# Last layer of a four-layer graph kernel: Exps gathered for four pairs, Squares one by one, eight Gaussian buffers, adj rows asked for five pairs ahead

**Trace summary.** The page is one execution under the profiler, slowest core; times in us unless marked ns, Lnnn a source line. Parts: engine busy times, 40 slices in busy tenths (PEclk is TensorE's granted clock), DMA queues, the critical chain, the costliest instruction groups (busy, mean ns, idle before and its releaser), DMA issues. The chain is left out here.

```text
span 4112.3 us, 67128 instructions
## 1 busy us (share of the span) xinstructions
PE 3791.4 (92%) x26016; PEld 2888.1 (70%) x26016; DVE 2875.4 (70%) x3867; ACT 3116.6 (76%) x3673; POOL 154.5 (4%) x261
## 2 busy tenths in 40 slices
PE   6688887679999999999999999999999999999996
PEld 5477775557777776777777777777777776777774
DVE  4234447967777777777777777777777777777778
ACT  3233334368888888888898889888889988888993
POOL 2110001610000000000000000000000000000000
PEclk9895556889999999999999999999999999999998
DMA  9300000389999999999989999999998899999882
GB/s 296 129 1 1 1 1 1 78 234 257 249 257 261 249 250 245 259 255 251 261 261 259 253 253 259 256 261 259 259 260 262 262 249 244 251 255 259 263 263 81
DMA packets 208857, 874.17 MB, mean 213 GB/s; under 512 B 45344, under 2 KB 61856, under 8 KB 142880
## 3 DMA queue, kind: packets, MB, share of 16 engines
q1 hardware_dynamic: 207952, 868.30, 76.0%
q10 hardware_dynamic: 592, 1.58, 0.1%
HBM read 855.12 MB, written 48.23 MB: 220 GB/s over the span
## 5 line engine op out<-in xcount | busy, mean ns | idle before, releaser
L907 PEld LDWEIGHTS l_ps_y<-big 128*128 128x128 f32 x16384 | 1868.4, 192 | 195.8 <-issue 195.8
L907 PE MATMUL l_ps_y<-big 128*128 128x128 f32 x16384 | 1966.1, 278 | 0.6 <-DVE big L979 0.6
L979 DVE SCALAR_TENSOR_TENSOR big<-big,adj_t 128x1024 f32<-128x1024 f32 x1024 | 1246.2, 1217 | 464.7 <-ACT big L947 464.7
L968 DVE TENSOR_TENSOR big<-l_ps_rf,wt 128x1024 f32<-128x1024 f32 x1024 | 1248.7, 1219 | 287.5 <-PE l_ps_rf L895 284.2
L947 ACT ACTIVATE big<-l_ps_v,col 128x1024 f32<-128x1024 f32 x1024 | 1085.1, 1110 | 233.2 <-PE l_ps_v L882 230.2
L882 PE MATMUL l_ps_v<-big,w 64*128 64x512 f32 x4096 | 975.9, 596 | 53.5 <-ACT big L947 36.8
L934 ACT ACTIVATE big<-big,col 128x1024 f32<-128x1024 f32 x512 | 574.0, 1146 | 157.2 <-DMA big<-e_rows_dram 156.2
L882 PEld LDWEIGHTS l_ps_v<-big,w 64*128 64x128 f32 x4096 | 386.2, 189 | 334.2 <-issue 250.4
L938 ACT ACTIVATE big<-big 128x1024 f32<-128x1024 f32 x512 | 513.0, 1049 | 2.9
L895 PE MATMUL l_ps_rf<-big,pick 64*128 64x512 bf16 x2048 | 395.8, 383 | 30.2 <-DVE big L968 29.6
L895 PEld LDWEIGHTS l_ps_rf<-big,pick 64*128 64x128 bf16 x2048 | 102.0, 93 | 362.8 <-DVE big L968 211.2
(11 more groups left out here) (110 smaller groups left out, 2113.8 us busy)
## 6 DMA issues: line engine op xcount, KB each, us to landing
adj_t<-a_rows_dram SPq DMA_DIRECT2D x512, 1024.0 KB, 11.8
big<-e_rows_dram SPq DMA_DIRECT2D x512, 512.0 KB, 8.6
e_rows_dram<-in_adjt_dram SPq DMA_DIRECT2D x64, 512.0 KB, 15.6
adj_parts_dram<-l3p_cut SPq DMA_DIRECT2D x96, 64.0 KB, 1.8
big<-adj_parts_dram SPq DMA_DIRECT2D x256, 24.0 KB
a_rows_dram<-big SPq DMA_DIRECT2D x32, 128.0 KB, 1.9
out_dram<-x_all SPq DMA_DIRECT2D x16, 256.0 KB, 2.4
wt<-in_weights_dram ACTq DMA_DIRECT2D x1, 1088.0 KB, 5.1
```

What stands on the lines that cost most here:

```text
L907: last = nc.tensor.matmul(ps_y[:, 0:P], ws[:, w, c], ha[:, w, c], start=s == 0 and u == 0 and j == 0, stop=s == PPG - 1 and u == 1 and j = ...
L968: nc.vector.tensor_tensor(ws[:, w, :].rearrange("p (j f) -> p j f", f=P), ps_rf[:, :].rearrange("p (j f) -> p j f", f=P), w2_rows, ALU.mul ...
L979: nc.vector.scalar_tensor_tensor(dst, dst, -LN2, sides, ALU.add, ALU.mult).then_inc(ha_ok, 1)
```

**Starting point.**

| what | value |
|---|---|
| median of 3 runs | 4074.63 us |
| lowest and highest run | 4071.23 and 4134.52 us |
| the profiled execution | 4114.09 us, its span 4112.3 us |
| PE busy | 3791.4 us (92%) |
| DVE busy | 2875.4 us (70%) |
| ACT busy | 3116.6 us (76%) |
| PE, DVE, ACT busy from 900 to 4080 us | 3111.40, 2388.97, 2767.14 us |
| DMA share and rate from 900 to 4080 us | 0.91, 252 GB/s |
| function table loads in the last layer | 256 + 256, 328.4 us each |
| issue to landing, e rows and masking rows | 8.6 and 11.8 us |

**Task.**

```python
def _L3_gnn_ref(r, e, A, W1, b1, W2, b2, Wa, Wd1, bd1, Wd2, bd2):
    def ssp(x):
        return jax.nn.softplus(x) - LN2
    offsets = jnp.linspace(0.0, CUTOFF, NG, dtype=jnp.float32)    # NG = 64
    width = offsets[1] - offsets[0]
    coeff = -0.5 / (width * width)
    diff = e[:, :, :, None] - offsets
    g = jnp.exp(coeff * diff * diff)
    h = ssp(jnp.einsum('bijg,fg->bijf', g, W1) + b1)
    Wf = jnp.einsum('bijf,gf->bijg', h, W2) + b2
    rf = jnp.einsum('bjd,fd->bjf', r, Wa)
    Am = A[:, :, :, None]
    Wf = Wf * Am
    y = jnp.einsum('bjf,bijf->bif', rf, Wf * Am)
    y = ssp(jnp.einsum('bif,df->bid', y, Wd1) + bd1)
    y = jnp.einsum('bid,ed->bie', y, Wd2) + bd2
    return y
...
x = _layernorm(x + _L3_gnn_ref(x, adj, adj, ...), axis=-1)
```

**Change tried.** There are eight Gaussian buffers for four: four where they were, three new ones, and one in the weights of the earlier layers, which are no longer read then. SyncE asks for the adj rows of a pair five pairs ahead of the masking rows of the pair in hand, for one. ScalarE does the Exps of four pairs in a row, in every fourth step, and the Squares singly, each behind the Softplus of a step, for the group of four to come (one, one and two in the steps between). The computation is the same.

```diff
--- before.py
+++ after.py
@@ -787,10 +787,12 @@
 
 
         AHEAD, OUT = 2, 3
-        AB, AG = 4, 4
+        AB, AG, LEAD = 4, 8, 5
         WS = 4
         with ExitStack() as cx, nc.Block() as block:
-            gauss = big[:, 4096:8192].rearrange("p (u c) -> p u c", u=AG)
+            more = cx.enter_context(nc.sbuf_tensor("l3_gauss_more", [P, 3, 1024], F32))
+            gauss = ([big[:, 4096 + n * 1024:4096 + (n + 1) * 1024] for n in range(4)] + [more[:, n, :] for n in range(3)]
+                     + [wt[:, 0:ROWS, :].rearrange("p a b -> p (a b)")])
             ha, ws = (big[:, 2 * B * P + n * 4096:2 * B * P + (n + 1) * 4096].rearrange("p (u c) -> p u c", u=WS) for n in range(2))
             a2 = adj_t[:, 0:AB * PAIR_ROWS * P].rearrange("p (u c) -> p u c", u=AB)
             ps_v = cx.enter_context(nc.psum_tensor("l3_ps_v", [P, 2, 1024], F32))
@@ -836,13 +838,12 @@
                         sp.dma_start(rf_ring[side * NG:side * NG + 3, part, :].rearrange("t (s c) -> t s c", s=HPAIRS),
                                      src[side]).then_inc(rf_in[part], 16)
 
-                def load_adj(b, s):
-
-                    r = b * PPG + s
-                    if is_later(r, AG):
+                def load_adj(r):
+
+                    if r >= AG:
                         sp.wait_ge(v_mm, 2 * (r - AG) + 2)
-                    src = e_rows[b, s].unsqueeze(1).to_broadcast([2 * SPREAD, NG // SPREAD, ROWS * P])
-                    sp.dma_start(gauss[:, s % AG, :], src).then_inc(g_in[s % AG], 16)
+                    src = e_rows[r // PPG, r % PPG].unsqueeze(1).to_broadcast([2 * SPREAD, NG // SPREAD, ROWS * P])
+                    sp.dma_start(gauss[r % AG], src).then_inc(g_in[r % AG], 16)
 
                 def load_a2(b, s, taken):
 
@@ -855,19 +856,14 @@
                     sp.dma_start(a2[:, s % AB, :].rearrange("p (j i) -> p j i", i=P),
                                  src.partition_broadcast(P)).then_inc(a2_in[s % AB], 16)
 
-                def loads(b, more):
-                    after = b + 1 if isinstance(b, int) else sp.snap(b + 1)
+                for r in range(LEAD):
+                    load_adj(r)
+                for b in range(B):
                     taken = [b * (2 * PPG) - 2 * HPAIRS * (1 - part) for part in range(2)]
                     for s in range(PPG):
-                        if s + 1 < PPG:
-                            load_adj(b, s + 1)
-                        elif more:
-                            load_adj(after, 0)
+                        if b * PPG + s + LEAD < B * PPG:
+                            load_adj(b * PPG + s + LEAD)
                         load_a2(b, s, taken)
-
-                load_adj(0, 0)
-                for b in range(B):
-                    loads(b, b + 1 < B)
 
             @block.tensor
             def _(pe):
@@ -880,7 +876,7 @@
                     for side in range(2):
                         half_p = slice(side * NG, (side + 1) * NG)
                         last = nc.tensor.matmul(ps_v[:, u, side * 512:(side + 1) * 512], w1[half_p, :],
-                                                gauss[half_p, s % AG, u * 512:(u + 1) * 512], start=True, stop=True)
+                                                gauss[r % AG][half_p, u * 512:(u + 1) * 512], start=True, stop=True)
                     last.then_inc(v_mm, 1)
 
                 def rf_spread(b, s, k, u):
@@ -926,16 +922,16 @@
 
             @block.scalar
             def _(act):
-                def gaussians(b, s, live):
-
-                    pairs = [back(b, s, 0), back(b, s + 1, 0)]
-                    for c, r, k in pairs:
-                        act.wait_ge(g_in[r % AG], c * (16 * (PPG // AG)) + 16 * (r // AG + 1))
-                        nc.scalar.activation(gauss[:, r % AG, :], gauss[:, r % AG, :], ACT.Square,
-                                             bias=col[:, C_NOFF:C_NOFF + 1]).then_inc(sq_ok, 1)
-                    for c, r, k in pairs:
-                        act.wait_ge(sq_ok, k + 1)
-                        nc.scalar.activation(gauss[:, r % AG, :], gauss[:, r % AG, :], ACT.Exp, scale=coeff).then_inc(g_ok, 1)
+                def square(k):
+
+                    act.wait_ge(g_in[k % AG], 16 * (k // AG + 1))
+                    nc.scalar.activation(gauss[k % AG], gauss[k % AG], ACT.Square,
+                                         bias=col[:, C_NOFF:C_NOFF + 1]).then_inc(sq_ok, 1)
+
+                def exponent(k):
+
+                    act.wait_ge(sq_ok, k + 1)
+                    nc.scalar.activation(gauss[k % AG], gauss[k % AG], ACT.Exp, scale=coeff).then_inc(g_ok, 1)
 
                 def step(b, s, live):
                     if live(AHEAD):
@@ -946,8 +942,17 @@
                                 act.wait_ge(y_mm, 2 * k + u - WS + 1)
                             nc.scalar.activation(ha[:, (2 * r + u) % WS, :], ps_v[:, u, :], ACT.Softplus,
                                                  bias=col[:, C_B1:C_B1 + 1]).then_inc(sp_ok, 1)
-                    if s % 2 == 0 and live(0):
-                        gaussians(b, s, live)
+                    now = b * PPG + s
+                    if now == 0:
+                        for k in range(4):
+                            square(k)
+                    if now % 4 == 0:
+                        for k in range(now, min(now + 4, B * PPG)):
+                            exponent(k)
+                    ahead = {1: (3,), 2: (3,), 3: (3, 4)}.get(now % 4, ())
+                    for k in ahead:
+                        if now + k < B * PPG:
+                            square(now + k)
                 all_pairs(act, step)
 
             @block.vector
```

**After the run.** Change in run time: +1.6%.

The changed kernel took 4145.95 us in the median of 4 runs (4140.02 to 4158.54), the kernel before 4076.76 us in 4 runs (4071.23 to 4134.52). The ratio is 1.0156, with a 95% interval of 1.0109 to 1.0202. The prediction was 4018 us, range 3990 to 4055.

The account below looks back on a forecast made before the run. The prediction took TensorE to set the pace in the last layer, held up by late loads. Of about 100 us lost, 60 were thought available in a timed run; 57 us off the 4075 us median gave 4018 us, range 3990 to 4055.

Parts of the forecast that it names:

- TensorE repeats a pair in 6.03 us and loses about 100 us over 64 graphs to late e rows: Last layer: TensorE's quiet pace is 6.03 us per pair, actual 6.22; the excess, about 100 us, begins at the loads.
- Asked for two to three pairs ahead, 12 us or more, most waits for e rows go: ScalarE before its Squares: requests move from one to two pairs ahead, so most of 117 waits, 141.4 us, should go.
- The hole between softpluses becomes 6.6 us instead of 6.8: ScalarE, last layer: the longest gap between softpluses goes from 6.8 to 6.6 us, half as often, so it still fits.
- two table loads in eight pairs: ScalarE, last layer: Exps in fours save two table loads in eight pairs, but ScalarE is not the limit.
- If the profiled 4114 us against 4075 is late loads, 60 us are to be had: Whole kernel: if late loads explain profiled 4114 against timed 4075 us, only 60 of the 100 us can be gained.
- The rival named beforehand: ScalarE: four Exps delay the next softplus 1 us too long in 128 groups, giving 4146 us; no chance of its own.
- The transfers are busy for most of the stage and may stay late in places: Loads of the last layer: the reason given for the range 3990 to 4055 us; no size of its own.

**Why the prediction was wrong.**

The prediction was 4018 us, 1.4% faster; the kernel took 4146 us, 1.6% slower (ratio 1.0156, 1.0109 to 1.0202).

**The main cause** is that the adj rows for the Gaussians (the e rows of the traces) are asked for five pairs ahead, into eight buffers, in the same queue as the masking rows, the second copy of adj, which kept their four. With ScalarE's order of before and only the early requests and their buffers the kernel took 4147.8 us (ratio 1.0255, 1.017 to 1.0341), at least as much as the whole change; with the whole change but three pairs ahead it took 4071.5 us (ratio 1.005). The early requests make the transfers slower, not merely earlier: from 920 to 4000 us the 16 DMA engines are busy for 0.97 of the time instead of 0.93 while they move 254 GB/s instead of 256, and a load of masking rows lands 19.4 us after its request instead of 11.8. Its four buffers leave it about 18.4 us, so VectorE waits 283 us for masking rows, for which it had no wait before. A pair then takes 6.27 us, which is its 1.585 MB at 253 GB/s, where TensorE's own pace of 6.02 us would need 263. The same loads by themselves, with no computation beside them, have two ways of moving: a quick one at 302 to 319 GB/s, in which the engines go from one kind of load to the other together, and a slow one at 252 to 265 GB/s, in which they don't. What tips them into the slow one is open.

Step by step:

- "TensorE repeats a pair in 6.03 us and loses about 100 us over 64 graphs to late e rows." The pace was right, it is seen in quiet stretches of both kernels. The place of the loss, the loads, was right too. Its nature was not. I read it as a request made too late; it was in large part transfers that move too slowly. The kernel before has such stretches as well: from 3360 to 3440 us its engines are busy all the time (1.00), move 240 GB/s and leave TensorE busy for 74.94 of 80 us. An earlier request doesn't shorten that. And late e rows cost less than I took them to: with three pairs ahead ScalarE waited 216 us for them, more than the 141.4 us of before, and the kernel took only half a per cent longer than before.
- "Asked for two to three pairs ahead, 12 us or more, most waits for e rows go." This is the step that failed. It took the landing time of before, 8.6 us, as given. It became 16.6 us, 8 us more, where one pair more of lead before the Square is 6 us, and the waits for e rows went from 141.4 us to 256.5. The sum also had no term for what the new requests do to the masking rows. Where ScalarE kept its old order, with its Squares later, the early requests did take away every wait for e rows, and the kernel still took 4147.8 us, with VectorE waiting 320.7 us for masking rows. The queue is part of a loop. Before, 3.4 loads were under way on average, after the change 5.9 (from their issues and landings, 920 to 4000 us). The likely reason, argued from the order of the waits, is that a late e row used to hold back ScalarE, TensorE and with them all further requests; with e rows five pairs ahead that brake acts later, and the queue fills until the masking rows, whose buffers didn't grow, are late instead.
- "The hole between softpluses becomes 6.6 us instead of 6.8." Measured 6.5 us. The Exps in fours were said to save two table loads in eight pairs; they save four, 256 of 512 in the layer. ScalarE's busy time from 900 us on fell by over 350 us, which was worth nothing: three pairs ahead, with that order, has a ratio of 1.005.
- "If the profiled 4114 us against 4075 is late loads, 60 us are to be had." Not tested. Runs of the kernel before spread from 4027 to 4134 us over all chips, which fits transfers that fall into one way of moving or the other; but only one of its executions has a trace.
- The rival named beforehand, four Exps that push a softplus past what TensorE tolerates, 4146 us, gave the measured time by chance. Its mechanism didn't occur: TensorE waited 6.4 us for ScalarE in front of the first product, 33.5 before. "The transfers are busy for most of the stage and may stay late in places" was the warning that should have been the rival, with a price.

What stays open is what puts the engines out of step. Small loads of rf parts don't: without them the kernel took 4160.3 us. Nor is it one of the two things alone in which three ahead differs from five, the lead and the order of the two requests. With e rows asked for four pairs ahead the kernel took 4137.8 us with the request for e rows behind that for masking rows, and 4151.2 us with it before and made no earlier than with three pairs ahead. The number of loads under way makes it likely and doesn't decide it: by themselves, loads with three of each kind under way moved at 302 GB/s in one stage and 259 in the same stage again. Nor is it shown whether an engine that lags makes packets slow or slow packets make it lag; the packet counts show only that the two go together. That an empty queue brings the engines back together is not the answer: with three pairs ahead, the quickest of the traces, there was no load under way for only 0.3% of the time, and with five ahead and a cap of two pairs there always was one. Single engines did run out of work there (busy for 0.86 and 0.89 of the time); whether that is what helps, no run tests.

**What to carry to other kernels.**

When the DMA engines are busy for 0.9 of a stage, a deeper prefetch is not free slack: read the landing times as a result of the loop, and ask which wait now keeps the queue short and which will after the change. Give all streams that share the queue the same lead in time (advice from the waits here, not tested); here e rows got four more buffers and the masking rows behind them none. And compare busy share with GB/s: more busy for the same rate says that the transfers themselves have become slower, and then fewer under way can be quicker (three pairs ahead instead of five: ratio 1.005 instead of 1.0156).

**What the runs showed of the hardware.**

- The two kinds of load have very different rates by themselves, with all 16 engines busy: masking rows, 8 KB packets that all 128 partitions read from the same 8 KB, 417 GB/s; e rows, 4 KB packets, 234 GB/s.
- In turn they move at 302 to 319 GB/s while most of the time all engines are at one kind, and at 252 to 265 GB/s when they are not, with the same program. In one stage of three of each under way a median 8 KB packet took 316 ns in the quick stretch (318 GB/s) and 498 ns in the slow one (265 GB/s).
- All these loads go through SyncE's one queue. The Trainium skill (DMA: Bandwidth & Descriptors, "Queues, rings and completion order") describes such a queue as one ring on each of the 16 engines, taken in ring order. The packet counts fit one ring on each engine: 12 and 4 packets of two different loads of the same queue under way at one moment.
